# Recurrent stage: VectorE forms all four low parts of the next group's attention output

## The edit

GpSimd's `split_output` goes, and with it its two calls for each next group. VectorE, which already made the low parts of tiles 2 and 3, makes those of tiles 0 and 1 too: tile 0 after this group's last product of the MLP's gates, ahead of the product with the states, and tile 1 after the gated readout, ahead of the sorting rounds 3 to 10. VectorE's function is the one that was there; it counts the same semaphores.

```diff
@@ GpSimd @@
-            def split_output(g, t):
-
-                pool.wait_ge(o_hi_ready, g * NT + (t + 1))
-
-                wait_from(pool, y_ready, g * NT + (t - 1))
-                pool.tensor_tensor(oT_lo[:, t % 2], oT[:, t % 2].rearrange("p h b s -> p h (b s)"), oT_hi[:, t % 2],
-                                   ALU.subtract).then_inc(o_lo_ready[0], 1)
-
             def body(g, more):
-                if more:
-                    for t in range(HT):
-                        split_output(g + 1, t)
                 deviation(g, 1)
                 if more:
                     deviation(g + 1, 0)
@@ VectorE, body(g, more) @@
                     dve.wait_ge(in_ready, g * NF + (n + 2))
                     dve.tensor_tensor(mlp[:, c], in_ps[(n + 1) % 3][:], sv[:, c], ALU.mult
                                       ).then_inc(read_by_dve, 1)
+                if more:
+                    split_output(g + 1, 0)
                 for c in range(C):
                     n = 5 * C + c
                     dve.wait_ge(in_ready, g * NF + (n + 1))
@@
                 for c in range(C):
                     dve.wait_ge(sz_ready, g * C + (c + 1))
                     dve.tensor_tensor(sz[:, c], z[:, c], sz[:, c], ALU.mult).then_inc(mixed, 1)
+                if more:
+                    split_output(g + 1, 1)
                 if later:
                     rounds(3, 11)
```

## What the kernel has to compute

```python
x = x + attention_output @ Wo                     # 2048 -> 256, heads side by side
xn = layernorm(x)
f  = tanh(xn @ w_f)
g  = sigmoid(xn @ w_i) * silu(xn @ w_v)
states = scan(lambda s, fg: fg[0] * s + fg[1], init_state, (f, g))   # along the sequence
readout = silu((xn @ w_q) * states)
local   = (xn @ w_up) * silu(xn @ w_gate)
x = x + readout @ w_ro + local @ w_down
x = x + moe(layernorm(x))                         # top 8 of 64 experts
```

## Where the time went without the edit

| | |
|---|---|
| time, median of 3 runs | 3471.07 us (3470.85 to 3473.96) |
| time of the profiled execution | 3467.48 us |
| its span | 3465.7 us |
| busy: PE, DVE, ACT, POOL | 93%, 71%, 60%, 41% of the span |
| recurrent stage, one group (3000 to 3060 us) | PE 50.46 us busy, DVE 44.01, ACT 12.24, POOL 5.78 |
| low parts by GpSimd | 6, of 4.57 to 4.63 us each |
| low parts by VectorE | 10, of 2.29 us each |

### Profiler output for the unedited kernel

One profiled execution on the slowest core, in us unless ns is written; L12 is line 12 of the kernel. 1 busy time (PEld: TensorE's weight loads), 2 busy tenths in 40 slices (PEclk: granted clock), 3 DMA queues, 4 the chain that ended last, 5 costly groups with the idle time before them and its releaser, 6 DMA issues. The chain is left out here.

```text
span 3465.7 us, 80852 instructions
## 1 busy us (share of the span) xinstructions
PE 3216.7 (93%) x22266; PEld 3080.7 (89%) x22266; DVE 2465.0 (71%) x6777; ACT 2073.3 (60%) x4099; POOL 1417.7 (41%) x1087
## 2 busy tenths in 40 slices
PE   7999999999999999999999999999999996876464
PEld 6899999999999999999999999999999995765353
DVE  6577777777777777777777777777777774676311
ACT  6666666666666666666666666666666663221232
POOL 5454444444444444444444444444444431110585
PEclk9999999999999999999999999999999998987787
DMA  5322222222222222222222222222222227331588
GB/s 201 128 78 78 81 79 79 79 77 77 77 78 77 77 77 77 77 77 77 77 78 81 78 78 80 77 77 77 77 78 77 77 79 168 69 74 58 136 209 201
DMA packets 246636, 316.69 MB, mean 91 GB/s; under 512 B 96432, under 2 KB 197424, under 8 KB 246576
## 3 DMA queue, kind: packets, MB, share of 16 engines
q1 hardware_dynamic: 225856, 246.21, 22.3%
q10 hardware_dynamic: 8432, 50.86, 4.1%
q0 software_dynamic: 12288, 18.88, 2.8%
HBM read 263.59 MB, written 52.28 MB: 91 GB/s over the span
## 5 line engine op out<-in xcount | busy, mean ns | idle before, releaser
L667 POOL TENSOR_TENSOR attn_kT_lo<-attn_kT_raw,attn_kT_hi 128x416 fp32r<-128x416 f32 (+1 forms) x512 | 497.0, 971 | 937.7 <-DVE attn_kT_hi L811 937.7
L900 DVE TENSOR_TENSOR attn_pT<-attn_pT 128x512 fp32r<-128x512 f32 (+1 forms) x896 | 575.8, 643 | 124.4 <-ACT attn_pT L784 111.7
L1020 PE MATMUL attn_o_ps<-attn_pT,attn_v_hi 128*128 128x256 f32 (+1 forms) x3328 | 642.4, 284 | 7.5 <-DVE attn_pT L900 1.9
L883 DVE CUSTOM_DVE_ANT_0 attn_probs<-attn_s,attn_row_b 128x416 f32<-128x416 f32 (+1 forms) x1024 | 571.0, 567 | 55.7 <-PE attn_s L989 55.2
L735 ACT ACTIVATE attn_probs<-attn_probs,attn_shift,attn_rqb 128x801 f32<-128x801 f32 (+1 forms) x512 | 538.0, 1051 | 76.9 <-DVE attn_shift L926 76.9
L1020 PEld LDWEIGHTS attn_o_ps<-attn_pT,attn_v_hi 128*128 128x128 f32 (+1 forms) x3328 | 549.5, 188 | 33.3 <-DVE attn_pT L900 24.4
L784 ACT ACTIVATE attn_pT<-attn_pT 128x512 fp32r<-128x512 f32 (+1 forms) x896 | 500.5, 559 | 123.3 <-PE attn_pT L1003 123.0
L847 DVE TENSOR_TENSOR attn_v_lo<-attn_v,attn_v_hi 128x512 fp32r<-128x512 f32 (+1 forms) x448 | 292.0, 652 | 374.5 <-ACT attn_v_hi L759 374.5
L1003 PE MATMUL attn_pT<-handed_ident,attn_probs 128*128 128x128 f32 (+1 forms) x3328 | 512.9, 273 | 2.4 <-ACT attn_probs L735 0.6
L759 ACT ACTIVATE attn_v_hi<-attn_v 128x512 fp32r<-128x512 f32 (+1 forms) x448 | 254.2, 567 | 391.8 <-PE attn_v L967 331.7
L1020 PE MATMUL attn_o_ps<-attn_pT,attn_v_lo 128*128 128x256 f32 (+1 forms) x1664 | 464.1, 279 | 0.0
(11 more groups left out here) (194 smaller groups left out, 6211.8 us busy)
## 6 DMA issues: line engine op xcount, KB each, us to landing
attn_row_b<-scratch_rows SPq DMA_DIRECT2D x128, 544.0 KB, 3.8
attn_row_b<-scratch_rows SPq DMA_DIRECT2D x128, 416.0 KB, 3.6
kept_c_raw<-ctxT ACTq DMA_DIRECT2D x31, 1602.0 KB, 7.9
scratch_qT<-query_qw SPq DMA_DIRECT2D x16, 1024.0 KB, 4.4
attn_q_raw<-scratch_qT SPq DMA_DIRECT2D x32, 512.0 KB, 3.2
scratch_oT<-attn_oT SPq DMA_DIRECT2D x128, 128.0 KB, 1.8
rec_oT<-scratch_oT SPq DMA_DIRECT2D x32, 512.0 KB, 6.3
scratch_rows<-attn_factors_T SPq DMA_DIRECT2D x520, 1.9 KB, 1.3
```

The costliest lines, as they stand in the source:

```text
L667: pool.tensor_tensor(kT_lo[:, h % 2, a:z], kT_raw[:, g % 2, 0:z - a], kT_hi[:, h % 2, a:z], ALU.subtract).then_inc(kT_lo_ready, 1)
L883: dve.tensor_tensor_reduce(out=probs[:, h % 2, q, a:z], in0=s_bank(n)[:, 0:z - a], in1=krb[:, a:z], scale=1.0, scalar=LOWEST, op0=ALU.mult ...
L900: dve.tensor_tensor(pT[:rows, bank, 0:n, 1], pT_ps[bank][:rows, 0:n], pT[:rows, bank, 0:n, 0], ALU.subtract).then_inc(pT_lo_ready, 1)
L1020: last = pe.matmul(o_ps[:], v[:n, hh // 2, t, head], pT[:n, bank, i, low], start=t == 0 and n3 == 0, stop=t == NT - 1 and n3 == 2)
```

## A guess before measuring

TensorE and VectorE were taken to set the time in turns; groups gaining 3.1, 1.7 and 1.1 us give about 6 us, 7 with part of the clock's share: 3464 us predicted, range 3459.5 to 3469.5, chance of faster 0.50.

## On the chip

Change in run time: -0.24%.

The kernel with the change takes 3461.99 us (median of 9 runs, 3459.26 to 3466.07) against 3470.91 us for the kernel before (9 runs, 3466.43 to 3475.18): ratio 0.9976, 95% interval 0.9967 to 0.9986, so 5 to 11 us less. The profiled execution took 3460.28 us with a span of 3458.2 us.

A forecast was written before the change was run, and what follows sets the result against it.

The forecast's parts named there:

- The cause: GpSimd's second low part stretches one VectorE instruction in each of three groups, losing about 4.4 or 4.2 us, on the path.
- The gain ahead of the tenth input product: Without GpSimd's work the product behind the scan begins 4.1 us earlier in the second group, some 0.7 less in the others.
- The low part of tile 0 on VectorE: Added 2.29 us falls into VectorE's wait for the last input products; 0.3 us on the path, 0.1 in later groups' sums.
- The low part of tile 1 on VectorE: Added 2.29 us ahead of the sorting: hidden in the first group, counting in full in the second and third.
- The clock: TensorE idles less before its next input products, which may spare a clock drop: uncertain gain of 0 to 1.5 us a group.
- forecast without clock: Each group's gain less both added low parts: 3.1, 1.7 and 1.1 us, together about 6 us.
- The way to a slower kernel: Stall hides behind TensorE, low parts and reloads on all three groups' path: 13.7 us, about 3479 us; slower by over 0.2%: 0.05.
- The later reload of the two buffers: The two buffers are reloaded later with the change; claimed that this should still land in time.

## Looking back

### Why the prediction was right, and which term was too small

**The cause.** The forecast was a faster kernel, 3464 us; measured were 3461.99 us against 3470.91 us, ratio 0.9976 (0.9967 to 0.9986). The main cause is the one it named: GpSimd's subtraction for tile 1 of the next group ran beside the recurrence on VectorE, and one VectorE instruction in each of three groups waited for GpSimd to end before it did its own work (4.67 us for a product of 8 columns that takes 0.24 us alone, 5.46 and 5.17 us for scans that take 1.23). It is shown and not only argued: with all low parts on VectorE, and GpSimd doing two subtractions that nobody needs, the scans took 5.3 to 5.5 us again and the kernel 3473.68 us, 1.0013 times the time before; with memsets in their place no scan was over 1.23 us and the kernel took 3462.82 us. With the low part of tile 1 alone back on GpSimd the gain was gone (0.9999 times the time before, 0.9989 to 1.0008); with that of tile 0 alone it was not (3459.88 us).

The Trainium skill says it on its page "SBUF — State Buffer", section "Who interferes with whom": a VectorE instruction with two SBUF inputs contends with a GpSimd instruction that reads SBUF, not with one that only writes it. The trace agrees in each part: scan (5.3 to 5.5 us) and two-tensor product (3.36 us) stopped beside a subtraction, not beside a memset (1.23 and 0.69 us), and a product with one input in PSUM (0.69 us) stopped by neither.

**The gain ahead of the tenth input product.** The forecast took 4.1 us for the second group, from the end of the sigmoid that the product behind the scan also needs, and some 0.7 us less for the first and third. Counted from GpSimd's reciprocal root that opens each group, the tenth input product starts 3.5, 4.4 and 3.6 us earlier. Right, with some luck in how close each group comes: in the traces without a stretched instruction this stretch takes 20.7 to 22.3 us a group, in the two of the kernel before 24.4 to 25.8. The forecast overlooked that GpSimd's low part of tile 0 did harm too, if little: a product of two SBUF tensors took 1.07 and 1.01 us instead of 0.69 in the second and third group.

**The low part of tile 0 on VectorE.** Put at 0.3 us on the path in the first group and 0.1 in the others. TensorE waits 0.25 to 0.26 us for it in each. From the tenth input product to the first projection all groups now take 4.72 us, where 4.30 us are enough at full clock without that wait (the first group before; all three when GpSimd makes this low part). So it costs 0.42 us a group, 1.3 in all against the forecast's 0.5. Too small.

**The low part of tile 1 on VectorE.** Hidden in the first group, 2.29 us each in the second and third: right. TensorE waits 2.40 us ahead of the fourth output product in both, where it waited 0.17. With that subtraction on GpSimd beside the sorting, VectorE began to sort 2.2 us earlier, and the kernel took 3459.51 us.

**The clock, the term that was mis-sized.** The forecast allowed 0 to 1.5 us a group, without rows to size it by, and counted about 1 us in all. What the clock was worth is read from how much earlier TensorE starts its work. Before, it had idled 2 to 3 us and then 0.5 to 1.9 us, and parts of its ninth to twelfth input products ran at 1.2 GHz; after, all of the tenth to twelfth ran at 2.4. From the tenth input product to the first projection the groups took 4.30, 6.37 and 5.84 us before, so the slow products cost 2.1 us in the second and 1.5 us in the third. Behind the fourth output product the second group won 0.3 us more, and the third gave 1.1 us back: its third projection, behind the same idle 4.2 us of TensorE, had two thirds at 3.78 and 2.99 us, where they took 3.61 and 2.05 us before. That leaves about 2.8 us, nearly three times what was counted.

| group | forecast without clock | measured without clock | clock | measured |
|---|---|---|---|---|
| first | 3.1 | 3.0 | 0.0 | 3.00 |
| second | 1.7 | 1.6 | 2.4 | 4.02 |
| third | 1.1 | 0.8 | 0.4 | 1.24 |
| sum | 5.9 | 5.4 | 2.8 | 8.26 |

The column without clock is the measured group less the clock's part, which is an estimate from the starts above. TensorE's busy time would say more, 173.70 us instead of 178.09 with the same matmuls, 4.4 us less. But 2.5 us of these lie ahead of the tenth input product, where VectorE sets the time: the first group's ninth product was slow, and TensorE still waited 0.53 us for VectorE behind it. With memsets on GpSimd TensorE was busy 177.73 us, and the three groups took 208.68 us all the same, against 216.17 before and 207.91 with the change. So the clock added to the gain (about 2.8 of 8.3 us), and the rest is the stall that is gone, less the cost of the low parts. How much the clock would give again isn't known exactly: in a second trace of the kernel before, TensorE was busy 180.03 us and the three groups took 218.19 us, 2.0 us more, and in the third group the slow products stood elsewhere. That the slow products follow from the stall is not settled either: with the unneeded subtractions TensorE waited nearly as long ahead of both products and ran them at full clock.

**The way to a slower kernel** was that the stall hides behind TensorE and both low parts stand on the path of all groups. The first half is refuted by TensorE's waits ahead of the ninth and tenth input products, 11.1 us before and 2.2 us after. Its sum doesn't add up either: 13.7 us on top of 3471 give about 3485 us, and the 3479 us named take off 5.8 us for a gain that is called small. The later reload of the two buffers did no harm either: in the second group the high part of tile 2 was made from 3017.55 us on, and VectorE took it up at 3025.55.

### What to carry to other kernels

Before work is moved to GpSimd to unload VectorE, look at what VectorE does at that moment: beside a scan, or a product of two SBUF tensors, a GpSimd operation that reads SBUF stops it for the rest of its own run; beside max, match_replace or an operation with one of its two inputs in PSUM it costs next to nothing. In a profile this shows as a short VectorE instruction that takes many times its median and ends with a GpSimd one, or its own duration behind it; the min/median/max of a line finds it where the mean hides it. Whether the move pays depends less on the 4.6 against 2.29 us of the operation than on its place: the same subtraction on GpSimd gave 0.9999 of the old time beside the scan and 0.9965 beside the sorting.

### What the runs showed of the hardware

- The stop works both ways. A scan that started 0.21 us ahead of GpSimd's subtraction kept its 1.22 us, and the subtraction took 5.43 us instead of 4.6. The Trainium skill has this on the page "SBUF — State Buffer", section "SBUF: two separate sides": whichever starts first holds the shared port for its whole instruction. The trace agrees where the starts lie apart; in one case of the kernel before, the product of 8 columns was recorded 0.02 us ahead of GpSimd's subtraction (3000.74 and 3000.76 us) and was the one that waited.
- The length of the stopped instruction made no difference: 8 columns waited 4.4 us, and 512 columns 4.2 and 3.9 us.
- A memset of 128 x 2048 numbers took GpSimd 1.81 us, a subtraction of that size 4.6 us.
